# Fused attention and expert layer: one send of routed rows moved three slots on, last weight splits moved from GpSimd to VectorE

**Profile.** One profiled execution on the slowest core, in us unless ns is written; L12 is line 12 of the kernel. 1 busy time (PEld: TensorE's weight loads), 2 busy tenths in 40 slices (PEclk: granted clock), 3 DMA queues, 4 the chain that ended last, 5 costly groups with the idle time before them and its releaser, 6 DMA issues.

```text
span 1040.5 us, 22893 instructions
## 1 busy us (share of the span) xinstructions
PE 921.8 (89%) x6344; PEld 691.6 (66%) x6345; DVE 876.4 (84%) x2284; ACT 830.8 (80%) x2270; POOL 571.9 (55%) x491
## 2 busy tenths in 40 slices
PE   1569999999999999999999999999998738899990
PEld 0247787778787777777787877777777614555550
DVE  6999999998999999999989999999989888333334
ACT  4689999999898989999998989899988466334340
POOL 3665565666666565656666565756565228632321
PEclk9789999999999999999999999999999959999996
DMA  9600030000000000000000000000006757777768
GB/s 350 269 1 1 4 150 2 16 11 5 11 5 10 5 15 0 15 0 15 10 5 10 5 10 5 15 0 15 0 32 186 183 145 141 155 161 166 159 146 267
DMA packets 93736, 70.28 MB, mean 68 GB/s; under 512 B 65680, under 2 KB 87952, under 8 KB 91888
## 3 DMA queue, kind: packets, MB, share of 16 engines
q1 hardware_dynamic: 83584, 54.26, 19.2%
q0 software_dynamic: 3408, 9.34, 3.1%
q10 hardware_dynamic: 6704, 6.20, 2.1%
HBM read 43.01 MB, written 15.53 MB: 56 GB/s over the span
## 4 chain that ended last, share of the span: by engine, by line
PE 50%; issue 20%; POOL 14%; DVE 9%; DMA 4%; ACT 1%; SPq 1%; POOLq 0%; ACTq 0%; DVEq 0%
PE ps_qkv L367 8%; PE ps_s L349 6%; POOL sfac L945 6%; PE ps_o L411 6%; PE ps_y L399 6%; PE ps_qkv L1110 5%; PE ps_pT L386 3%; PE ps_qT L426 3%; POOL rows L901 3%; POOL pp L937 3%; PE ps_qT L1110 2%; PE ps_s L1123 2%; PE ps_o L1123 2%; PE ps_pT L1110 2%; PE ps_qkv L377 2%
## 5 line engine op out<-in xcount | busy, mean ns | idle before, releaser
L945 POOL TENSOR_TENSOR sfac<-svar,neghalf 128x6 f32<-128x6 f32 x128 | 253.5, 1981 | 179.4 <-DVE svar L751 179.4
L367 PE MATMUL ps_qkv<-w_parts,xsq 128*128 128x512 f16 (+1 forms) x1024 | 194.5, 335 | 23.3 <-DVE w_parts L604 16.9
L532 ACT ACTIVATE pp<-ps_s,nmax 128x128 f32<-128x128 f32 x512 | 185.0, 402 | 17.4 <-DVE nmax L734 14.2
L937 POOL TENSOR_TENSOR pp<-pp,rinv 128x512 f32<-128x512 f32 x128 | 133.9, 1046 | 102.1 <-DVE rinv L730 101.7
L367 PEld LDWEIGHTS ps_qkv<-w_parts,xsq 128*128 128x128 bf16 x1024 | 102.0, 100 | 81.2 <-issue 29.3
L349 PE MATMUL ps_s<-qkT 128*128 128x128 f32 x1024 | 137.0, 277 | 0.0
L399 PE MATMUL ps_y<-wp_parts,catq 128*128 128x256 f16 x1024 | 132.7, 273 | 2.4 <-DVE catq L796 2.4
L411 PE MATMUL ps_o<-pT,vv 128*128 128x256 f32 x512 | 131.7, 380 | 0.0
L560 ACT ACTIVATE qkT<-ps_qT,lnq 128x512 f32<-128x512 f32 x128 | 105.5, 824 | 27.5 <-PE ps_kT L426 27.4
L349 PEld LDWEIGHTS ps_s<-qkT 128*128 128x128 f32 x1024 | 126.1, 194 | 0.1
L756 DVE TENSOR_TENSOR work<-work,sfac 128x768 f32<-128x768 f32 x128 | 122.8, 960 | 0.0
(11 more groups left out here) (196 smaller groups left out, 1834.7 us busy)
## 6 DMA issues: line engine op xcount, KB each, us to landing
w_parts<-in_wunit SPq DMA_DIRECT2D x7, 1024.0 KB, 10.7
qkT<-rows ACTq DMA_DIRECT2D x39, 129.0 KB, 2.6
w_parts<-in_wup SPq DMA_DIRECT2D x4, 1024.0 KB, 4.8
wp_parts<-in_wpunit SPq DMA_DIRECT2D x7, 512.0 KB, 15.9
rows<-in_pads SPq DMA_DIRECT2D x8, 387.0 KB, 9.2
w_raw<-in_wup SPq DMA_DIRECT2D x3, 1024.0 KB, 6.2
ctx_raw<-in_ctxT SPq DMA_DIRECT2D x16, 128.0 KB, 2.1
w_raw<-ybuf SPq DMA_DIRECT2D x8, 256.0 KB, 4.7
```

The costliest lines, as they stand in the source:

```text
L367: last = nc.tensor.matmul(dst, xq[:, version, c, :], wt[:, u, c, lo:lo + w], start=(c == 0 and half == 0), stop=(c == KC - 1 and half == 1))
L532: last = nc.scalar.activation(pp[:, k % 2, j, :], ps_s[:, j * P:(j + 1) * P], ACT.Exp, bias=nmax[:, k % 2, j:j + 1], scale=1.0, accum_out= ...
L937: nc.gpsimd.tensor_tensor(pp[:, k % 2, :, :], pp[:, k % 2, :, :], rinv[:, k % 2, :].unsqueeze(2).to_broadcast([P, UH, P]), ALU.mult).then_ ...
L945: nc.gpsimd.tensor_tensor(sfac[:, k % 2, :], svar[:, :], neghalf[:, :], ALU.pow).then_inc(s.fac, 1)
```

**Starting point.**

| what | value |
| --- | --- |
| median of three runs | 1040.32 us (1039.34 to 1042.93) |
| the profiled execution's own time | 1042.44 us |
| its span | 1040.5 us |
| busy over the span | PE 921.8 (89%), DVE 876.4 (84%), ACT 830.8 (80%), POOL 571.9 (55%) us |
| 200 to 800 us (attention) | of 600 us: PE 586.01, DVE 558.57, ACT 559.08, POOL 370.07 busy |
| 862 to 890 us (first expert tiles) | of 28 us: PE 24.85, DVE 20.06, ACT 18.04, POOL 26.11 busy |
| 890 to 1015 us (expert tiles) | of 125 us: PE 121.94, DVE 48.90, ACT 48.90, POOL 41.30 busy |
| last `rows` send issued, first tile load issued | 841.49, 845.25 us |
| first expert matmul | 850.43 us |

**Computes.**

```python
# x: (16, 128, 256); ctx: (16, 128, 256); 16 heads of 128, 8 key/value groups
h = x + xattn(layernorm(x), ctx)      # self and cross attention, fp8-rounded linears
xf = layernorm(h).reshape(-1, 256)    # 2048 tokens
probs = softmax(xf @ gate_w.T)        # 8 experts
weights, selected = top_k(probs, 2)
weights = weights / weights.sum(-1)
for e in range(8):                    # w1, w3: 512x256, w2: 256x512
    y = silu(xf @ w1[e].T) * (xf @ w3[e].T) @ w2[e].T
    out += cw[:, e] * y               # cw: the token's weight for expert e, or 0
return h + out
```

**Modification.** For all batches but the last two that are routed, the second of the two sends is made in slot 2 of the following batch, behind the factors of that slot; the first stays in slot 7. In the expert stage the low parts of `down` weights 4 to 7 are made by VectorE in one instruction each (GpSimd took two), behind tiles 5 to 8, and the `up` weights are split behind tiles 0 to 4 instead of 0 to 6; one more round of tiles is written out ahead of the loop. SyncE reads the four goals (how many sends of `ybuf` to wait for) behind its first transposes instead of behind the last, and ScalarE reads the first tile's row number before it waits for the sends of `rows`.

```diff
--- before.py
+++ after.py
@@ -55,6 +55,7 @@
 NCST = C_DEST + B * K_TOP
 V_Q, V_K, V_V, V_QX = range(4)
 PIECE = 1024
+R_SECOND = 2
 UP_SLOT = {2: 4, 3: 5, 4: 6, 5: 7}
 DOWN_SLOT = {4: 5, 5: 6, 6: 7}
 
@@ -957,7 +958,16 @@
                 nc.gpsimd.tensor_tensor(row_part(b - 2, 1), x2[:, :], row_part(b - 2, 0), ALU.subtract).then_inc(s.x2_lo, 1)
 
             if u == R_SEND and has(b - 2):
-                both_sent(b)
+                if isinstance(b, int) and b >= B:
+                    both_sent(b)
+                else:
+                    need_b(pool, s.tail0, b, -1)
+                    need_b(pool, s.pos_ok, b, -1)
+                    send(0, s.sent0, row)
+            if u == R_SECOND and has(b - 3) and not (isinstance(b, int) and b > B):
+                need_b(pool, s.x2_copied, b, -2)
+                need_b(pool, s.tail1, b, -2)
+                send(1, s.sent1, row)
             if isinstance(b, int) and b == 0:
                 if u + LEAD < NU:
                     centred(u + LEAD)
@@ -1006,14 +1016,14 @@
     yy = [t[:, i * n:(i + 1) * n].rearrange("p (k b d) -> p k b d", k=K_TOP, b=PAIR)
           for t, count in ((raw_up, 4), (raw_down, 2), (vv, 2)) for i in range(count)]
     meta = sb("t_meta", [P, R, 2])
-    UP_AT = {0: (4, (0, 1)), 1: (5, (0,)), 2: (5, (1,)), 3: (6, (0,)), 4: (6, (1,)), 5: (7, (0,)), 6: (7, (1,))}
-    DOWN_AT = {1: 4, 3: 5, 5: 6, 7: 7}
+    UP_AT = {0: (4, (0, 1)), 1: (5, (0, 1)), 2: (6, (0, 1)), 3: (7, (0,)), 4: (7, (1,))}
+    DOWN_AT = {5: 4, 6: 5, 7: 6, 8: 7}
     dest = sb("t_dest", [P, R], i32)
     pmark = sb("t_mark", [P, 1])
     warm = sb("t_warm", [P, 1])
     ps_g, ps_u, ps_d = a.ps_qkv, a.ps_qpT, (a.ps_s, a.ps_o)
 
-    names = ("in0 in1 in2 in3 xt0 xt1 xt2 xt3 ht0 ht1 g_ok u_ok silu h_ok h_hi h_lo down y_ok meta_ok dest_ok marked scaled "
+    names = ("in0 in1 in2 in3 xt0 xt1 xt2 xt3 ht0 ht1 g_ok u_ok silu h_ok h_hi h_lo down y_ok meta_ok dest_ok marked "
              "sent0 sent1 sent2 sent3 sum0 sum1 stored0 stored1").split()
     s = namedtuple("Semaphores", names)(*[es.enter_context(nc.semaphore("t_" + name)) for name in names])
     y_in = [es.enter_context(nc.semaphore(f"t_y_in{i}")) for i in range(B // PAIR)]
@@ -1045,19 +1055,21 @@
         return R * r + k if isinstance(r, int) else r * R + k
 
     def rounds(eng, slot, last):
-        for n in range(2 * R):
+        for n in range(3 * R):
             slot(n // R, n % R)
-        with eng.Fori(2, ROUNDS) as r:
+        with eng.Fori(3, ROUNDS) as r:
             for u in range(R):
                 slot(r, u)
         for n in range(R * ROUNDS, last):
             slot(n // R, n % R)
 
-    def tokens_sent(eng):
-        eng.wait_ge(a.s.planned, 17)
-        goals = [eng.value_load(m.goal[0:1, i:i + 1], min_val=16, max_val=16 * ((NT - i + R - 1) // R)) for i in range(R)]
+    def tokens_sent(eng, goals):
         for i in range(R):
             eng.wait_ge(sent[i], goals[i])
+
+    def goals_of(eng):
+        eng.wait_ge(a.s.planned, 17)
+        return [eng.value_load(m.goal[0:1, i:i + 1], min_val=16, max_val=16 * ((NT - i + R - 1) // R)) for i in range(R)]
 
     def all_sent(eng):
         for i in range(R):
@@ -1084,10 +1096,12 @@
                 need(sp, s.down, r, k - 1)
                 sp.dma_start(hT[:, k % 2, :, :], hh[:, k % 2, :], transpose=True).then_inc(ht_in[k % 2], 16)
 
-        for n in range(NT + L_HT):
+        slot(0, 0)
+        goals = goals_of(sp)
+        for n in range(1, NT + L_HT):
             slot(n // R, n % R)
 
-        tokens_sent(sp)
+        tokens_sent(sp, goals)
         for i in range(B // PAIR):
             for k in range(K_TOP):
                 rows_back(sp, i, k)
@@ -1102,7 +1116,7 @@
                 e = pe.value_load(m.expi[0:1, bass.ds(at(r, u), 1)], min_val=0, max_val=E_ - 1)
                 landed(pe, xt_in, r, u)
                 need(pe, s.h_ok, r, u - 1)
-                if isinstance(r, int) and r < 2:
+                if isinstance(r, int) and r < 3:
                     pe.wait_ge(m.xw_lo, e * KC + KC)
                 for first, bank, done in ((0, ps_g, s.g_ok), (1, ps_u, s.u_ok)):
                     for c in range(KC):
@@ -1146,6 +1160,9 @@
             start = act.value_load(m.rowi[0:1, bass.ds(at(r, k), 1)], min_val=0, max_val=E_ * REG + (SPARE - 1) * P)
             landed(act, xt_in, r, k - R)
             need(act, s.meta_ok, r, k - R + 1)
+            if isinstance(r, int) and (r, k) == (0, 0):
+                act.wait_ge(a.s.sent0, 16 * B)
+                act.wait_ge(a.s.sent1, 16 * B)
             act.dma_start(xg[:, i, :], m.rows[bass.ds(start, P), :]).then_inc(x_in[i], 16)
 
         def slot(r, u):
@@ -1174,8 +1191,6 @@
         down_high(0)
         up_high(1)
         act.wait_ge(a.s.row_ok, 1)
-        act.wait_ge(a.s.sent0, 16 * B)
-        act.wait_ge(a.s.sent1, 16 * B)
         tile_load(0, 0)
         down_high(1)
         tile_load(0, 1)
@@ -1221,6 +1236,8 @@
                 nc.vector.tensor_copy(dest[:, k % R:k % R + 1], meta[:, k % R, 1:2]).then_inc(s.dest_ok, 1)
             if isinstance(r, int) and R * r + u in UP_AT:
                 up_low(*UP_AT[R * r + u])
+            if isinstance(r, int) and R * r + u in DOWN_AT:
+                down_low(DOWN_AT[R * r + u])
 
         down_low(0)
         up_low(1)
@@ -1238,13 +1255,6 @@
             nc.vector.tensor_tensor(h, h, yy[i][:, 1, :, :], ALU.add).then_inc(s.sum1, 1)
 
     def gpsimd(pool):
-        def down_low(e):
-            pool.wait_ge(m.xp_hi, e + 1)
-            pool.wait_ge(m.xp_lo, e)
-            nc.gpsimd.tensor_scalar(m.down_raw[e], m.down_raw[e], WS, None, ALU.mult).then_inc(s.scaled, 1)
-            pool.wait_ge(s.scaled, e - UH + 1)
-            nc.gpsimd.tensor_tensor(m.wp_lo[:, e, :, :], m.down_raw[e], m.wp_hi[:, e, :, :], ALU.subtract).then_inc(m.xp_lo, 1)
-
         def slot(r, u):
             k = u - L_DOWN
             if live(r, k):
@@ -1255,8 +1265,6 @@
                 nc.gpsimd.tensor_tensor(pmark[:, 0:1], m.ident[:, 0:1], m.ident[:, 0:1], ALU.mult).then_inc(s.marked, 1)
                 nc.gpsimd.indirect_dma_start(out=m.ybuf[:, :], out_offset=bass.IndirectOffsetOnAxis(ap=dest[:, k % R:k % R + 1], axis=0),
                                              in_=y[:, k % R, :], in_offset=None).then_inc(sent[k % R], 16)
-            if isinstance(r, int) and R * r + u in DOWN_AT:
-                down_low(DOWN_AT[R * r + u])
 
         rounds(pool, slot, LAST)
 
```

**Outcome.** The edit saved 1.6% of the run time.

The changed kernel takes 1024.11 us (median of 4 runs, 1023.71 to 1024.37) against 1041.22 us for the kernel before on the same chip (4 runs, 1039.34 to 1042.93): ratio 0.9835, interval 0.9821 to 0.9849. That is 17.1 us less (15.7 to 18.6 by the interval), and inside the predicted range of 1020 to 1032 us. The profiled execution took 1024.08 us.

What follows compares the result with a forecast made beforehand. The prediction took TensorE to bound the attention stage: 1040.3 - 16.4 (removed waits) + 1.5 (returning waits, shorter slots) - 0.4 (other parts) gave about 1025 us; it predicted 1025.5 us, between 1020 and 1032.

Steps and rivals of the forecast that it cites:

- the wait: Attention stage, slot 7: TensorE waits 1.17 us per batch for GpSimd's product behind two sends; moving one should remove it.
- the send in slot 2 is free: Slot 2 of the next batch: product would end at 487.9 to 488.3, TensorE wants it at 488.46; tight, mostly free.
- should follow: Attention stage: VectorE and ScalarE, at 93% of the stretch, would be at 95% and keep up with TensorE.
- waits in slot 2: Attention stage: about 1.5 us of the 16.4 us gain lost to waits returning in slot 2 and to shorter slots.
- the goals are read in time that SyncE waits anyway: SyncE's reads of the goals: moving them falls inside time SyncE waits anyway; counted among the small parts.
- The row number: Between the last send and the first load: reading the first row number early saves perhaps 0.5 us.
- the splits come out at nothing: Expert stage: taking four splits from GpSimd removes a 1.3 us TensorE gap; fuller first tiles on VectorE can cost as much.

**Why the total was right and its terms were not.**

**The main cause.** Each batch of 128 tokens goes through slots 0 to 7, and GpSimd writes its routed rows to memory with two indirect transfers, the sends. About 10 of the 17 us come from the second send, moved out of slot 7, where it held up the product that TensorE waits for: with the send moved alone the kernel took 1031.53 us (before, on the same chip, 1041.09). About 4 us come from the register reads (moved alone 1037.71 us) and about 3.5 us from the weight splits (moved alone, with the third round of tiles that they need, 1037.81 us). By their ratios the three come to 1.00 + 0.41 + 0.36 = 1.77%, the whole change to 1.65%.

**Right: the wait, and that the send in slot 2 is free.** The prediction read that TensorE's one wait per batch, 1.17 us, was for a product that GpSimd made late behind two sends, and that slot 2 had room for one of them. The wait behind the sends is gone, and in slot 2 the product now ends 0.21 us before TensorE takes it. The prediction had this slack at 0.2 to 0.6 us; it took 488.46 us from the chain for the start of the transposes, which TensorE's timeline before has at 488.30, so that by its own estimate the slack was 0.0 to 0.4 us.

**Wrong: that VectorE and ScalarE "should follow".** The prediction took all 1.17 us of TensorE's wait, for 14 batches, as 16.4 us and gave back 1.5 us for waits in slot 2. The batch shrank by 0.72 us (a little more in the first and last), 10.1 us over 13 batches, and none of the loss lies in slot 2. VectorE was busy 93% of the stretch, but all of its idle time except 0.20 us a batch lay in other slots. What it won is what the late product cost it, a clamp held up for 0.46 us by GpSimd's product (0.74 us instead of 0.28) and 0.20 us of waiting for late scores, 0.66 us together. The rest of TensorE's wait came back as one of 0.46 us a slot later. In the changed kernel with one power of GpSimd moved from ahead of the product to a slot later, that wait fell to 0.23 us and the 13 batches still took 610.75 us (610.81 without): TensorE's wait for `xc`, the next batch's normalised input that VectorE makes, 2.4 us later, grew from 0.17 to 0.39 us instead.

**Wrong: that the goals are read in time that SyncE waits anyway.** The prediction put SyncE's four reads of the goals (how many sends of result rows to wait for) at nothing. The chain before names a send's landing at 1019.25 us, 0.04 us ahead of the reads of the result rows. But SyncE had ended its last transpose at 1015.96 us, and four register reads of 0.8 us each happened to end when that send landed. With the reads moved, the result rows are fetched 0.17 us behind the last transpose, before that send is even issued. That is worth about 3.2 us, where the prediction had nothing. The row number, which ScalarE reads for the first tile's load and which the prediction put at 0.5 us, gave 0.9 (3.76 to 2.87 us from the last send to the first load).

**Wrong: that the splits come out at nothing.** The splits make the two float16 parts of each expert weight. The prediction saw one gap of 1.3 us of TensorE and set a like loss on VectorE against it. With only the engine of the low parts changed from GpSimd to VectorE the kernel took 1039.02 us (before, on the same chip, 1041.97), and the way through the tiles was 154.63 us against 158.04 before. Traces of kernels with untouched splits give 155.94 to 158.04 us, so the gain is clear in its sign and not in its size. GpSimd's two instructions, 4.9 to 5.9 us a weight, held up VectorE's two-element copy, up to 1.94 us instead of 0.16; behind the longest hold, the transpose came so late that TensorE waited 1.30 us. The rest of the gain was not followed to a cause. VectorE, 20 of 28 us busy there, took four instructions of 1.22 us instead without making the way longer. How much of the final 3.5 us is placing is not settled: the third round that the placing needs costs about 2.4 us when put in alone (1043.70 us).

So it was luck that the total came out: almost 5 us too much in the batches (14.9 us predicted, 10.1 measured) and almost 7 too little behind them (0.4 us predicted; 0.9, 3.0 and 3.2 measured in the two traces) cancel.

**What to carry to other kernels.**

Here a wait on the critical path was worth what the next busiest engine could give back in that same slot, and not what its share over the stage left: look whether that engine has idle time there, right behind the wait that is to go. When the chain names a transfer's landing right before an engine goes on, look at when that engine's own last instruction ended and whether it reads registers in between; reads that need nothing late belong ahead of the last work. And an instruction on GpSimd is to be costed with what it holds up on VectorE beside it.

**What was not expected of the hardware.**

- A register read by SyncE from on-chip memory took 0.8 us: the gap that holds four of them is 3.21 to 3.34 us in five kernels, and 0.17 us once they are moved away. No row of the profile shows them; they are a gap between two issues.
- A VectorE copy of 128x2 took 1.94 us while GpSimd subtracted 128x1024, and ended 0.03 us after it. The Trainium skill (SBUF — State Buffer, Who interferes with whom) says that copies can take the pair that GpSimd uses, and that the one that comes second waits for the whole instruction of the first; the trace agrees for this copy. Beside GpSimd's power of 1.98 us, VectorE's `tensor_scalar` of 0.28 us was not held.
- One more round of tiles written out ahead of the loop, with all else the same, made the kernel about 2.4 us slower (ratio 1.0021, 1.0008 to 1.0034). The cause is open.
